# Offset attention: repacking the skewed probabilities on ScalarE before the value products

**Trace summary.** How to read it: one execution, slowest core, us unless ns; L and a number is a source line. 1 busy time by engine, 2 the same in 40 slices (tenths; PEclk the granted TensorE clock), 3 DMA queues, 4 the chain that set the end, 5 groups by cost and what they waited for, 6 DMA issues and landing times. The chain is left out here.

```text
span 1535.0 us, 29658 instructions
## 1 busy us (share of the span) xinstructions
PE 1070.5 (70%) x8217; PEld 709.2 (46%) x8217; DVE 906.3 (59%) x2412; ACT 574.5 (37%) x1629; POOL 955.2 (62%) x866
## 2 busy tenths in 40 slices
PE   5438898897631112876653799999999755359996
PEld 4415555555211111554341355555555455348885
DVE  4748888886967894312113678778778343324443
ACT  1329888885100021322111333333332144235553
POOL 4948878874420166777776977768767047725554
PEclk9859999999755555978785999999999855579998
DMA  2221000000620102334336253453343442433331
GB/s 64 50 78 37 1 0 0 0 0 1 159 69 0 7 0 75 71 54 65 56 31 117 48 95 63 79 94 62 79 93 64 80 164 83 140 83 94 98 95 40
DMA packets 160704, 95.58 MB, mean 62 GB/s; under 512 B 100409, under 2 KB 153365, under 8 KB 159492
## 3 DMA queue, kind: packets, MB, share of 16 engines
q1 hardware_dynamic: 141909, 73.26, 21.3%
q0 software_dynamic: 16896, 21.23, 6.8%
q10 hardware_dynamic: 1839, 0.36, 0.1%
HBM read 53.52 MB, written 42.22 MB: 62 GB/s over the span
## 5 line engine op out<-in xcount | busy, mean ns | idle before, releaser
L1937 POOL TENSOR_TENSOR oa_prod_pool<-oa_q,oa_k 128x1680 f32<-128x1680 f32 (+1 forms) x64 | 247.7, 3903 | 83.8 <-ACT oa_q L2154 66.9
L2256 DVE TENSOR_TENSOR oa_prod_dve<-oa_p_q,oa_k 128x1728 f32<-128x1728 f32 (+7 forms) x128 | 151.1, 1224 | 8.7 <-ACT oa_k L2161 8.7
L517 POOL TENSOR_TENSOR at_probs<-at_probs,at_inv_sum 125x500 f32<-125x500 f32 x128 | 127.8, 1019 | 45.0 <-DVE at_inv_sum L797 44.8
L2781 POOL DMA_INDIRECT out_dram<-tp_result,tp_token x80 | 83.1, 1039 | 96.0 <-DVE tp_result L2890 83.8
L1522 POOL DMA_INDIRECT h_rows<-ec_y,ec_rows_out x64 | 102.1, 1596 | 24.3 <-issue 23.0
L1188 POOL TENSOR_TENSOR ch_numbers<-ch_hot_lo,ch_seq_no 125x2048 bf16<-125x2048 bf16 x8 | 42.5, 5315 | 102.7 <-DVE ch_hot_lo L1383 102.7
L2036 PE MATMUL oa_p_zk<-oa_dense,oa_v_ones 125*32 125x125 f32 x1024 | 91.7, 528 | 10.5 <-DMA oa_dense<-diagonals 9.0
L2853 ACT ACTIVATE tp_hidden<-tp_p_hidden,tp_now 128x256 f32<-128x256 f32 x160 | 70.5, 474 | 72.8 <-PE tp_p_hidden L2806 72.8
L717 ACT ACTIVATE at_probs<-at_p_s,at_neg_top 125x125 f32<-125x125 f32 x256 | 91.5, 402 | 0.0
L1613 ACT ACTIVATE ec_hidden<-ec_p_hidden,ec_b_now 128x512 f32<-128x512 f32 x64 | 43.6, 687 | 125.8 <-PE ec_p_hidden L1555 125.6
L714 ACT ACTIVATE at_probs<-at_p_s,at_neg_top 125x125 f32<-125x125 f32 x256 | 72.6, 374 | 42.0 <-DVE at_neg_top L786 41.8
(11 more groups left out here) (352 smaller groups left out, 2628.3 us busy)
## 6 DMA issues: line engine op xcount, KB each, us to landing
tp_rows<-slot_rows SPq DMA_DIRECT2D x40, 258.0 KB, 2.7
oa_dense<-diagonals SPq DMA_DIRECT2D x16, 500.0 KB
diagonals<-oa_probs SPq DMA_DIRECT2D x16, 462.0 KB
oa_dense<-diagonals SPq DMA_DIRECT2D x16, 372.0 KB
experts<-in_m_pack_dram SPq DMA_DIRECT2D x1, 4112.0 KB, 17.3
ec_w<-in_e_w_dram SPq DMA_DIRECT2D x16, 256.0 KB, 3.1
diagonals<-at_zeros SPq DMA_DIRECT2D x2, 1953.1 KB
oa_dense<-diagonals SPq DMA_DIRECT2D x16, 244.0 KB
```

Source lines behind the costliest of these rows:

```text
L517: pool.tensor_tensor(probs[f][:], probs[f][:], over(inv_sum[:, b, half * HALF:(half + 1) * HALF], L, 2), ALU.mult).then_inc(divided, 1)
L1937: last = pool.tensor_tensor(prod_pool[SLOT[u]][:, a:e, :, lo:L], query_window(q_sb[p], e - a, lo), key_window(p, e - a, first, lo), ALU.mult)
L2256: last = dve.tensor_tensor(prod_dve[SLOT[u]][:, a:e, :, lo:L], query_window(p_q, e - a, lo), key_window(p, e - a, first, lo), ALU.mult)
L2781: pool.indirect_dma_start(out=T.out_rows, out_offset=bass.IndirectOffsetOnAxis(ap=token[a][:, s:s + 1], axis=0), in_=result[a][:, s, :], i ...
```

**Old kernel.**

| what | value |
|---|---|
| time, median of 3 (lowest to highest) | 1537.71 us (1535.24 to 1538.39) |
| the profiled execution: its time, its span | 1536.87 us, 1535.0 us |
| busy over the span: PE, VectorE, ScalarE, GpSimd | 1070.5, 906.3, 574.5, 955.2 us |
| value products `values` (L2036): busy, mean of one | 91.7 us, 528 ns (x1024) |
| busy in 1040 to 1064 us: PE, VectorE, ScalarE, GpSimd | 23.84, 19.07, 7.77, 17.84 us |
| granted PE clock in 1040 to 1064 us | 1.00 of full speed |
| DMA share in 1058 to 1060, 1060 to 1064 us | 0.22, 0.00 |

**Computes.**

```python
j = pos[None, :] - deltas[:, None]          # token n, offset o: key n - o
valid = j >= 0
jc = jnp.maximum(j, 0)
kg = k[:, :, jc]
vg = v[:, :, jc]
km = kg * (1.0 + scale_embed)[None, None, :, None, :]
scores = jnp.einsum('bhnd,bhond->bhon', q, km) / math.sqrt(HD)
scores = scores + eff_pb.T[None, :, :, None]
scores = jnp.where(valid[None, None], scores, -jnp.inf)
attn = jax.nn.softmax(scores, axis=2)
out = jnp.einsum('bhon,bhond->bhnd', attn, vg)
```

**Modification.** The two landing arrays `dense[0]` and `dense[1]` become one, `dense`, and a second array, `packed`, of [key token, sequence x head, query token], takes the other's place. Four ScalarE copies per group (`pack`), one per sequence, bring the 8 heads of a sequence from the one into the other, and `values` reads `packed`, whose 125 columns adjoin. The loads into `dense` wait for the copies of the group before. One of the two clearings on GpSimd goes, with its semaphore.

```diff
@@ -1782,7 +1782,8 @@
         biased = sb("oa_biased", [128, NCH, GB, L])
         top = [sb(f"oa_top{i}", [L, NH]) for i in range(2)]
         probs = [sb(f"oa_probs{p}", [L, NO, GB, NH]) for p in range(2)]
-        dense = [sb(f"oa_dense{p}", [L, L, BH]) for p in range(2)]
+        dense = sb("oa_dense", [L, L, BH])
+        packed = sb("oa_packed", [L, BH, L])
         raw = sb("oa_raw", [128, 4, L])
         inv_sum = sb("oa_inv_sum", [L, GB, NH])
         gated = sb("oa_gated", [L, GB, D])
@@ -1824,7 +1825,6 @@
 
         h_in = [sem(f"oa_h_in{i}") for i in range(len(PIECES))]
         cleared = sem("oa_cleared")
-        first_cleared = sem("oa_first_cleared")
         stats_done = sem("oa_stats_done")
         mv_done = sem("oa_mv_done")
         eps_added = sem("oa_eps_added")
@@ -1852,6 +1852,7 @@
         exp_done = sem("oa_exp_done")
         skewed = [sem(f"oa_skewed{p}") for p in range(2)]
         dense_in = [sem(f"oa_dense_in{p}") for p in range(2)]
+        packed_done = sem("oa_packed_done")
         pv_done = sem("oa_pv_done")
         raw_kept = sem("oa_raw_kept")
         o_turned = sem("oa_o_turned")
@@ -1875,7 +1876,6 @@
 
             T.clear_old(sp)
             sp.wait_ge(cleared, 3)
-            sp.wait_ge(first_cleared, 1)
 
             def along_diagonals(g, p, w):
 
@@ -1896,10 +1896,10 @@
             def as_matrices(g, p, w):
 
                 T.wait_alone(sp, skewed[p], 16 * STORES * (w + 1))
-                if at_least(g, 2):
-                    T.wait_alone(sp, pv_done, 2 * (g - 1))
+                if at_least(g, 1):
+                    T.wait_alone(sp, packed_done, 4 * g)
                 for m, e in BLOCKS:
-                    sp.dma_start(dense[p][m:e, m:L, :], T.diagonals[p][PAD + m:PAD + e, m:L]).then_inc(dense_in[p], 16)
+                    sp.dma_start(dense[m:e, m:L, :], T.diagonals[p][PAD + m:PAD + e, m:L]).then_inc(dense_in[p], 16)
 
             for g in range(2):
                 along_diagonals(g, g, 0)
@@ -1912,7 +1912,7 @@
         @block.gpsimd
         def _(pool):
 
-            pool.memset(dense[1][:], 0.0).then_inc(cleared, 1)
+            pool.memset(dense[:], 0.0).then_inc(cleared, 1)
             def rstd_of(g):
                 pool.wait_ge(mv_done, GB * (g + 1))
                 if at_least(g, 1):
@@ -1943,7 +1943,6 @@
 
             rstd_of(0)
             rstd_of(1)
-            pool.memset(dense[0][:], 0.0).then_inc(first_cleared, 1)
             pool.wait_ge(cleared, 3)
             for g in range(4):
                 turn(g, g % 2)
@@ -2022,8 +2021,8 @@
                           ).then_inc(turned_made, 1)
 
             def values(g, p, w, i):
+                T.wait_alone(pe, packed_done, 4 * g + 2 * i + 2)
                 if i == 0:
-                    T.wait_alone(pe, dense_in[p], 16 * LOADS * (w + 1))
                     T.wait_alone(pe, v_kept, 2 * (g + 1))
                     T.wait_alone(pe, k_kept, min(g + 4, NG) if isinstance(g, int) else g + 4)
                 else:
@@ -2034,7 +2033,7 @@
                         for q in range(4):
                             h = 4 * half + q
                             last = pe.matmul(p_zk[32 * q:32 * q + 32, 2 * j + half, :], v_ones[p][:, b, h, :],
-                                             dense[p][:, :, b * NH + h], start=True, stop=True)
+                                             packed[:, b * NH + h, :], start=True, stop=True)
                 last.then_inc(pv_done, 1)
 
             def turn_sums(g, i):
@@ -2112,7 +2111,7 @@
                     sums(g, p, 8)
 
             T.wait_alone(pe, cleared, 3)
-            zeros = dense[1][:].rearrange("m n h -> m (n h)")
+            zeros = dense[:].rearrange("m n h -> m (n h)")
             for i in range(2):
                 last = pe.matmul(p_sc[i][:], zeros[:, 0:128], zeros[:, 0:512], start=True, stop=True)
             last.then_inc(scores_zeroed, 1)
@@ -2176,6 +2175,14 @@
                 act.wait_ge(sub_done, GB * g + b + 1)
                 act.activation(probs[p][:, :, b, :], probs[p][:, :, b, :], ACT.Exp).then_inc(exp_done, 1)
 
+            def pack(g, p, w, b):
+                if b == 0:
+                    act.wait_ge(dense_in[p], 16 * LOADS * (w + 1))
+                if at_least(g, 1):
+                    act.wait_ge(pv_done, 2 * (g - 1) + b // 2 + 1)
+                act.copy(packed[:, b * NH:(b + 1) * NH, :],
+                         dense[:, :, b * NH:(b + 1) * NH].rearrange("m n h -> m h n")).then_inc(packed_done, 1)
+
             def keep_raw(g, i):
                 act.wait_ge(pv_done, 2 * g + i + 1)
                 if at_least(g, 1) or i == 1:
@@ -2188,10 +2195,13 @@
                     act.wait_ge(rows_made, g)
                 act.copy(gatedT[:], p_gatedT).then_inc(gatedT_kept, 1)
 
-            def turn(g, p):
+            def turn(g, p, w):
                 if here(g - 1):
                     keep_vg(g - 1, 1 - p, 0)
                     keep_vg(g - 1, 1 - p, 1)
+                if here(g - 2):
+                    pack(g - 2, p, w - 1, 0)
+                    pack(g - 2, p, w - 1, 1)
                 if here(g + 1):
                     keep_zT(g + 1, 1 - p)
                 if here(g - 1):
@@ -2203,10 +2213,12 @@
                     exponential(g - 1, 1 - p, 2)
                     exponential(g - 1, 1 - p, 3)
                 if here(g - 2):
+                    pack(g - 2, p, w - 1, 2)
                     keep_raw(g - 2, 0)
                 if here(g - 3):
                     keep_gatedT(g - 3)
                 if here(g - 2):
+                    pack(g - 2, p, w - 1, 3)
                     keep_raw(g - 2, 1)
                 if here(g + 1):
                     keep_q(g + 1, 1 - p)
@@ -2219,12 +2231,12 @@
             keep_q(0, 0)
             keep_k(0, 0)
             for g in range(4):
-                turn(g, g % 2)
+                turn(g, g % 2, g // 2)
             with act.Fori(2, NG // 2 - 1) as k:
-                turn(2 * k, 0)
-                turn(2 * k + 1, 1)
+                turn(2 * k, 0, k)
+                turn(2 * k + 1, 1, k)
             for g in range(NG - 2, NG + 4):
-                turn(g, g % 2)
+                turn(g, g % 2, g // 2)
 
         @block.vector
         def _(dve):
```

**Estimate beforehand.** VectorE's loop of about 21.6 us was to limit a turn; fourteen steady turns gaining 1.6 us give 22 us, with the start's saving and the last turns' cost about cancelling: 1515 us, range 1502 to 1531.

**Outcome.** New time over old: 1.0182, so slower.

The changed kernel takes 1565.16 us (median of 4 runs, 1562.78 to 1565.80) against 1537.45 us before: a ratio of 1.0182, 95% interval 1.0169 to 1.0196. It is 28 us slower, where 22 us less was forecast. The profiled execution took 1562.78 us with a span of 1561.0 us.

What follows compares the result with a forecast made beforehand.

Steps and rivals of the forecast that it cites:

- the length of the copy: Four added ScalarE copies of 1000 elements per turn: about 1.05 us each, 4.2 us in all, from a 576 ns copy.
- strongest rival: ScalarE copies: one-in-32 reads cost double, 2 us a copy; 0.7 us a turn lost, ending near 1548 us; slower 0.08.
- the end of the stage: Last turns: copies ahead of the values cost about as much as the removed clearing saves, perhaps 2 us.
- the clearing saved at the start: Start of the stage: the removed clearing saves perhaps 2 us.
- TensorE's gain: Two batches of value products per turn: about 1.5 us each instead of 2.87, so 2.7 us less TensorE work.
- Room on ScalarE: ScalarE, busy 7.77 of 24 us, has the room for 4.2 us of copies per turn.
- the places of the waits: Two copies ahead of keep_zT, one ahead of the second batch: 0.8 us of new TensorE waits, leaving 1.9 us.
- VectorE as the next limit: Steady turns: 15.9 us on VectorE plus 5.4 on TensorE, a loop of about 21.6 us; gain at most 1.7 us.
- One landing array: Loads into the single array should not bind: they end by about 1059, before the copies could start.

**Why the prediction was wrong.**

**The main cause.** The change makes the kernel 28 us slower because the four copies that it adds per group last 1.99 us each, not 1.05, and they stand in ScalarE's fixed order on the loop that TensorE waits for. With nothing altered but the elements that a copy reads, 1000 adjoining ones instead of every 32nd (so that the output differs), the copy takes 1.03 us and the kernel 1514.86 us, 1.4% less than the kernel before on the same chip; as changed it is 1.8% more.

**The step that failed: the length of the copy.** The forecast sized a copy from a 500-element copy of 576 ns, whose elements adjoin, and took the step for free. It named the opposite as its strongest rival, "the one-in-32 reads cost ScalarE double, 2 us a copy", and gave a slower kernel 8 chances in 100. That rival is what happened: 1987 ns in the median. A hint was in the trace before. A TensorE matmul that read its columns one in 32 took 529 ns against 285 for adjoining ones, and the forecast built its gain on that row; it did not ask what the same step would cost the engine that was to take the reading over. When the step was put on the write side instead, with reads in runs of eight, the copy took 2080 ns and the kernel 1560.33 us.

The Trainium skill, "Advanced Engine Details and Errata", section "SBUF Cachelines", says that at least two hits on a 16-byte line are needed to hide the memory's latency, and that a different line at each access costs. The trace agrees: with steps of 128 or 500 bytes the copies take 1.99 and 2.08 us, with adjoining elements 1.03, and TensorE's matmul goes from a median of 532 to 270 ns. No copy here was run with a step between 4 and 128 bytes, so the 16 bytes themselves are not shown.

**The rival's own size.** The forecast had it at 0.7 us a turn, ending near 1548 us; measured was 1565. The 15 turns lost 14.4 us, 0.96 a turn. The rest is at the end of the stage, 11.1 us, where the forecast expected some 2 us, balanced by the clearing saved at the start. That saving does not show: from the first clearing to ScalarE's first copy of the queries it is 14.3 us before (820.1 to 834.37) and 14.4 after (819.7 to 834.08). At the end the copies are not hidden: even copies of 1.03 us cost 6.3 us there (62.7 us from the last copy of the queries to the last addition to H, against 56.4 without copies).

**TensorE's gain: right, and too small.** Forecast were 1.5 us for a batch of 32 matmuls instead of 2.87, 2.7 us a turn. A batch takes 1.06 us at full clock, and TensorE's work per turn fell by 3.5 us, from 23.01 to 19.56.

**Room on ScalarE: misread.** ScalarE was busy for a third of a turn, and even with the long copies for only 15.1 of 24.1 us. Busy share was not the question. In one turn of the changed kernel, ScalarE's work from its second copy of the values (keep_vg) to the end of the fourth copy of probabilities is 12.5 us in one piece with few gaps (1046.81 to 1059.34 us), and only 11.8 us later (1071.17) has TensorE come round to release the next such piece: a loop of 24.4 us. Copies of 1.03 us take 3.8 us out of it and leave some 20.5, an estimate from these numbers, less than the loop of the next paragraph. The forecast had the places of the waits right (zT, which the keys are made from, and the second batch) and 0.8 us for them; measured in that turn were 2.0 and 1.3 us. It did not have the fall of TensorE's clock to half in six of eleven turns, which last 0.5 us longer in the mean than the whole turns without one.

**VectorE as the next limit: right, with a slip in the sum.** The forecast read a loop of 15.9 us on VectorE and 5.4 us on TensorE from the trace before and put it at about 21.6 us; the two make 21.3. That is what appeared once copies were short or absent: turns of 21.27 to 21.33 us with TensorE waiting for VectorE's products.

**One landing array: right, it does not bind.** In 976 to 1146 us the queue that issues the loads waited for the exponentials and for its own stores, never for the copies.

What stays open: how much would be left if the copies were spread over places where TensorE has other work. With two of them moved behind the copy of the keys the kernel took 1584.32 us, some 20 us more; no other order was run.

**What to carry to other kernels.**

Moving a stepped access from one engine to another does not remove its cost; it moves it, so price it on the new engine too; here the ratio that the trace showed on the old one (529 to 285 ns) was close to that on the new one (1.99 to 1.03 us). Size new work on an idle engine by the gap at the place where it goes in, between what releases it and who waits for it, and not by the engine's busy share. When an experiment may alter the data, keep the copies and change only their access pattern: here that one change split "too long" from "wrong place".

**What the hardware showed.**

A ScalarE copy of 125 x 1000 fp32 within SBUF took 1.03 us with adjoining elements, 1.99 us with reads 128 bytes apart, and 2.08 us with reads in runs of eight and writes 500 bytes apart: about 1 ns more per element whichever side steps. TensorE's matmul of 125 fp32 columns took 532 ns (median) with columns 128 bytes apart and 270 ns with adjoining ones.

After idle times of 2.0 us (in the changed kernel) and 4.2 us (with the copies behind the keys) the next value batch ran at about half speed, 2.07 and 1.89 us instead of 1.06; the profile shows the granted clock at 0.50 of full speed in both, the 1.2 GHz level. Not every wait of that length brought it about: five of eleven turns of the changed kernel, each with a wait of 1.9 to 2.0 us, kept a clock of 1.00.
